# Attention and expert block on one core: two VectorE pieces split off to ScalarE and GpSimd, values product and first maximum chunk in other places of the PE order

## What was changed

ScalarE copies the inner masks MH out of MK, in two instructions of 64 partitions each, where VectorE compared them again. ScalarE copies the down product out of PSUM and GpSimd adds the residual, where VectorE did both in one instruction. On PE, the values product goes from behind PV to ahead of it, with a third VS buffer and another PSUM bank; x_turn goes ahead of the last score chunk, the first maximum chunk ahead of the second gate and up product, and the down product is split around a maximum chunk. On VectorE, the masked rows go ahead of the first transpose out of PSUM, the first statistics of the batch to come go to the start of the step, and the first two maxima go ahead of the hidden product. The spreading of the queries is split in two. Some of the order of the first batches is changed likewise.

```diff
--- before.py
+++ after.py
@@ -153,7 +153,7 @@
         R = [sb(f"R{p}", [P, NH, L // 4, 4], F16) for p in range(3)]
-        VS = [sb(f"VS{p}", [P, NT, NH, QR], F32) for p in range(2)]
+        VS = [sb(f"VS{p}", [P, NT, NH, QR], F32) for p in range(3)]
@@ -291,6 +291,7 @@
         s_yf = sem("s_yf")
+        s_yc = sem("s_yc")
         s_table = sem("s_table")
@@ -318,7 +319,7 @@
         def v_bank(bt):
-            return BC if bt.b < 2 else PO
+            return BC if bt.b < 2 else PO if bt.b == 2 else MX[0]
@@ -459,20 +460,20 @@
                     sp.wait_ge(s_r[bt.par], due)
-                sp.wait_ge(s_qa, bt.by(-2).count(1, 1))
+                sp.wait_ge(s_qa, bt.by(-2).count(2, 2))
                 for r in (0, 2):
...
             def step_all(trip, u):
-                cur, nxt3 = Batch(trip, u), Batch(trip, u + 3)
+                cur, nxt4 = Batch(trip, u), Batch(trip, u + 4)
                 load_m(cur, (2, 3))
...
                     store(late)
-                if nxt3.there():
-                    load_xf(nxt3)
+                if nxt4.there():
+                    load_xf(nxt4)
                 if cur.there():
@@ -506,6 +507,7 @@
             write_queries(x3)
+            load_xf(Batch(0, 5))
             load_keys(x3)
@@ -571,6 +573,8 @@
                 if n == 0:
+                    if bt.b > 2:
+                        pe.wait_ge(s_v, bt.count(1, 1))
                     pe.wait_ge(s_z[bt.par], bt.half(64, 64))
@@ -677,9 +681,9 @@
                 if half == 0:
-                    if bt.by(1).there() and bt.b > 0:
+                    if bt.b == 1:
                         pe.wait_ge(s_v, bt.by(1).count(1, 1))
-                    elif ends(bt):
+                    elif bt.b > 1:
                         pe.wait_ge(s_ot, bt.by(-1).count(2, 1))
@@ -693,7 +697,7 @@
                             h = 4 * (2 * half + gg) + j
-                            last = mm(pv_bank(bt, half)[32 * j:32 * j + 32, L * gg:L * gg + L], VS[bt.par][:, rt, h, :],
+                            last = mm(pv_bank(bt, half)[32 * j:32 * j + 32, L * gg:L * gg + L], VS[bt.b % 3][:, rt, h, :],
                                       PT[:, rt, h, :], start=rt == 0, stop=rt == NT - 1,
@@ -704,8 +708,10 @@
                     pe.wait_ge(s_rtmp, 6)
-                elif bt.b > 1:
+                elif bt.b == 2:
                     pe.wait_ge(s_ot, bt.by(-2).count(2, 1))
+                elif bt.b > 2:
+                    pe.wait_ge(s_tr, bt.by(-1).count(NCH, NCH - 1))
                 for t in range(NT):
@@ -798,6 +804,16 @@
+            def down_half(bt, t):
+
+                if not bt.there():
+                    return
+                if t == 0:
+                    pe.wait_ge(s_hm, bt.count(2, 2))
+                last = down_tile(bt, t)
+                if t == 1:
+                    last.then_inc(s_dn_full, 1)
+
             def down_last(t):
@@ -842,7 +858,7 @@
                 elif (due := bt.by(-1).count(1, 1)) is not None and not ends(bt):
-                    pe.wait_ge(s_yf, due)
+                    pe.wait_ge(s_yc, due)
                 for t in range(NT):
@@ -899,17 +915,17 @@
                 score_chunk(m1, 14)
+                x_turn(i2)
                 score_chunk(m1, 15)
-                x_turn(i2)
+                values(i1)
                 experts(m2)
...
                 pv(m1, 1)
-                values(i1)
                 gate_up(m2, 0)
                 project_qk(i2)
+                max_chunk(i1, 0)
                 gate_up(m2, 1)
-                max_chunk(i1, 0)
                 max_chunk(i1, 1)
@@ -929,8 +945,9 @@
                 score_chunk(i0, 8)
-                down(m2)
+                down_half(m2, 0)
                 max_chunk(i1, 9)
+                down_half(m2, 1)
                 x2_turn(m1)
@@ -1022,21 +1039,20 @@
             max_chunk(x2, 2)
+            project_out(x0)
             score_chunk(x1, 2)
...
             max_chunk(x2, 4)
-            project_out(x0)
-            for n in range(4, 9):
+            for n in range(4, 10):
                 score_chunk(x1, n)
...
             x2_turn(x0)
-            for n in range(9, 11):
-                score_chunk(x1, n)
-                max_chunk(x2, n + 1)
+            score_chunk(x1, 10)
+            max_chunk(x2, 11)
+            score_chunk(x1, 11)
             logits(x0)
-            score_chunk(x1, 11)
             max_chunk(x2, 12)
@@ -1133,17 +1149,17 @@
-            def spread_queries(bt):
+            def spread_queries(bt, s):
...
                     act.wait_ge(s_qzero, 2)
-                else:
+                elif s == 0:
                     act.wait_ge(s_qad[1 - bt.par], bt.by(-3).half(32, 32))
-                act.wait_ge(s_qk16, bt.count(2, 2))
-                copy(QA[:, :, :, 0:L].rearrange("p s a (x z) -> p s a x z", z=4)[:, :, :, :, 0],
-                     QK16[:, :, 0:L].rearrange("p s (x a) -> p s a x", a=4), ACT.Copy).then_inc(s_qa, 1)
+                act.wait_ge(s_qk16, bt.count(2, s + 1))
+                copy(QA[:, s, :, 0:L].rearrange("p a (x z) -> p a x z", z=4)[:, :, :, 0],
+                     QK16[:, s, 0:L].rearrange("p (x a) -> p a x", a=4), ACT.Copy).then_inc(s_qa, 1)
@@ -1215,12 +1231,12 @@
                     return
-                if bt.b < 2:
-                    act.wait_ge(s_ones, 2)
+                if bt.b < 3:
+                    act.wait_ge(s_ones, (2, 2, 3)[bt.b])
                 act.wait_ge(s_v_full, bt.count(1, 1))
-                if (due := bt.by(-2).count(2, 2)) is not None:
+                if (due := bt.by(-3).count(2, 2)) is not None:
                     act.wait_ge(s_pv_full, due)
-                copy(VS[bt.par][:, :, :, 0:C],
+                copy(VS[bt.b % 3][:, :, :, 0:C],
                      v_bank(bt)[:, 0:NT * D].rearrange("p (t h c) -> p t h c", t=NT, c=C), ACT.Copy).then_inc(s_v, 1)
@@ -1276,6 +1292,18 @@
+            def hidden_masks(bt):
+
+                if not bt.there():
+                    return
+                act.wait_ge(s_mk, bt.count(NE, NE))
+                if (due := bt.by(-1).count(2, 2)) is not None:
+                    act.wait_ge(s_hm, due)
+                for a in range(2):
+                    rows = slice(NI * a, NI * a + NI)
+                    copy(MH[rows, :, :], MK[rows, :, :].rearrange("p (e a) l -> p a e l", a=2)[:, a],
+                         ACT.Copy).then_inc(s_mh, 2)
+
             def weight_tanh(bt):
@@ -1291,6 +1319,17 @@
                 copy(RP1[:, :], REX[:, :], ACT.Copy, scale=0.5, bias=0.5).then_inc(s_rex, 1)
+
+            def result(bt):
+
+                if not bt.there():
+                    return
+                act.wait_ge(s_dn_full, bt.count(1, 1))
+                prev = Batch(bt.trip, bt.off - 2)
+                if (due := prev.half(16, 16)) is not None:
+                    act.wait_ge(s_y[prev.par], due)
+                copy(Y[bt.par][:, :, :], BB[:, 0:NT * D].rearrange("p (t d) -> p t d", t=NT),
+                     ACT.Copy).then_inc(s_yc, 1)
@@ -1333,6 +1372,7 @@
                 values(i1)
+                hidden_masks(m2)
                 qk(i2)
@@ -1343,12 +1383,14 @@
                 exps(i0, 5)
-                spread_queries(i2)
+                spread_queries(i2, 0)
                 exps(i0, 6)
+                spread_queries(i2, 1)
                 norm2(m1)
...
                 turned_x2(m1)
+                result(m2)
                 exps(i0, 9)
@@ -1384,7 +1426,8 @@
             exps(x0, 1)
-            spread_queries(x2)
+            spread_queries(x2, 0)
+            spread_queries(x2, 1)
             for n in range(2, 16):
@@ -1393,13 +1436,14 @@
             qk(x3)
-            for n in range(3, 7):
+            for n in range(3, 6):
                 exps(x1, n)
-            spread_queries(x3)
-            for n in range(7, 10):
+            spread_queries(x3, 0)
+            exps(x1, 6)
+            spread_queries(x3, 1)
+            for n in range(7, 11):
                 exps(x1, n)
             turned_x2(x0)
-            exps(x1, 10)
             exps(x1, 11)
@@ -1722,15 +1766,23 @@
+            def hidden_mask_second(bt):
+
+                if bt.there():
+                    hidden_mask_of(1)
+
             def hidden_mask_of(s):
...
+                if not bt.there():
+                    return
                 dve.wait_ge(s_ht, bt.count(1, 1))
                 dve.wait_ge(s_mh, bt.count(NE // 2, NE // 2))
-                dve.wait_ge(s_dn_full, bt.by(-1).count(1, 1))
+                if (due := bt.by(-1).count(1, 1)) is not None:
+                    dve.wait_ge(s_dn_full, due)
                 hidden_mask_of(0)
@@ -1767,6 +1819,7 @@
                 dve.wait_ge(s_dn_full, bt.count(1, 1))
+                dve.wait_ge(s_yf, bt.by(-1).count(1, 1))
                 prev = Batch(bt.trip, bt.off - 2)
@@ -1832,6 +1885,8 @@
                     dve.wait_ge(s_xm, due)
+                if (due := bt.by(-1).count(NE // 2, NE // 2)) is not None and not ends(bt):
```

(36 more changed lines are left out.)

## The program it belongs to

```python
def block(x):                                    # x: (16, 256, 128)
    h = layernorm(x)
    q, k, v = (heads(h @ W.T + b) for W, b in ((Wq, bq), (Wk, bk), (Wv, bv)))
    pos = dist_emb[clip(r - l, -64, 8) + 64]     # (256, 256, 8)
    s = (einsum('bhld,bhrd->bhlr', q, k) + einsum('bhld,lrd->bhlr', q, pos)) * 8 ** -0.5
    x = x + merge(softmax(s) @ v) @ Wo.T + bo
    h = layernorm(x)
    logits = h @ gate_w.T
    sel, rw = argmax(logits), sigmoid(max(logits))
    out = 0
    for e in range(8):
        xs = h * (rw * (sel == e))[:, None]
        out = out + (xs @ w_up[e].T) * silu(xs @ w_gate[e].T) @ w_down[e].T
    return x + out
```

## Where the time went without the edit

| | |
|---|---|
| median of 3 runs | 440.52 us (439.08 to 441.63) |
| the profiled execution | 440.31 us, span 438.5 us |
| mean granted TensorE clock | 0.988 of full speed |
| PE busy | 405.5 us, 92% |
| PEld busy | 355.0 us, 81% |
| DVE busy | 362.6 us, 83% |
| ACT busy | 263.3 us, 60% |
| POOL busy | 171.8 us, 39% |
| chain that ended last | PE 57%, DVE 30%, issue 7%, ACT 4% |
| DMA | 57.76 MB, 132 GB/s |

### Profiler output for the unedited kernel

How to read it: one execution, slowest core, us unless ns; L and a number is a source line. 1 busy time by engine, 2 the same in 40 slices (tenths; PEclk the granted TensorE clock), 3 DMA queues, 4 the chain that set the end, 5 groups by cost and what they waited for, 6 DMA issues and landing times.

```text
span 438.5 us, 18766 instructions
## 1 busy us (share of the span) xinstructions
PE 405.5 (92%) x7827; PEld 355.0 (81%) x7827; DVE 362.6 (83%) x966; ACT 263.3 (60%) x554; POOL 171.8 (39%) x306
## 2 busy tenths in 40 slices
PE   8898888999999999999999999999999999999856
PEld 3797777897979898897979798888979797988625
DVE  4888475898998888888988988888989979988775
ACT  7555566384848577484848586684848484656221
POOL 4669334270616253351717153442607160311010
PEclk9999998999999999999999999999999999999988
DMA  8311929358492919376584929284765739100000
GB/s 264 119 27 47 254 47 261 58 183 161 143 202 95 223 50 258 66 226 120 171 173 142 201 71 232 53 241 97 220 124 187 147 107 209 31 4 14 7 8 25
DMA packets 84276, 57.76 MB, mean 132 GB/s; under 512 B 7776, under 2 KB 76256, under 8 KB 84064
## 3 DMA queue, kind: packets, MB, share of 16 engines
q1 hardware_dynamic: 82848, 56.51, 50.9%
q10 hardware_dynamic: 1344, 0.06, 0.3%
HBM read 31.31 MB, written 24.77 MB: 128 GB/s over the span
## 4 chain that ended last, share of the span: by engine, by line
PE 57%; DVE 30%; issue 7%; ACT 4%; POOL 1%; DMA 1%; DVEq 0%; POOLq 0%; ACTq 0%
PE MX L558 10%; DVE MXR L1698 10%; PE SC L558 8%; PE MX L564 6%; PE SC L564 6%; DVE XM L1848 5%; DVE MK L1836 4%; PE BA L536 3%; PE BA L537 3%; PE BA L538 3%; ACT PT L1102 2%; DVE OT L1656 2%; PE BB L536 2%; DVE MH L1712 2%; PE BB L538 2%
## 5 line engine op out<-in xcount | busy, mean ns | idle before, releaser
L1698 DVE TRANSPOSE_TENSOR_REDUCE MXR<-MX 128x16 f32<-128x512 f32 x256 | 176.6, 704 | 38.4 <-PE MX L564 33.6
L1102 ACT ACTIVATE PT<-SC 128x512 f32<-128x512 f32 x248 | 142.0, 601 | 36.8 <-PE SC L564 34.0
L558 PE MATMUL MX<-Z,K 128*128 128x128 f16 (+1 forms) x1056 | 103.0, 218 | 7.8 <-DVE MXR L1698 3.4
L558 PE MATMUL SC<-Z,K 128*128 128x128 f16 x992 | 96.5, 218 | 1.7 <-ACT PT L1102 1.3
L558 PEld LDWEIGHTS MX<-Z,K 128*128 128x128 f16 x1056 | 65.1, 98 | 16.5 <-DVE MXR L1698 11.4
L564 PE MATMUL MX<-R,TZ 128*128 128x64 f16 x1354 | 69.7, 192 | 0.0
L558 PEld LDWEIGHTS SC<-Z,K 128*128 128x128 f16 x992 | 62.5, 98 | 6.1 <-ACT PT L1102 4.5
L564 PE MATMUL SC<-R,TZ 128*128 128x64 f16 x1270 | 65.5, 192 | 0.0
L2034 POOL TENSOR_SCALAR OC<-OC 128x256 f16<-128x256 f32 x14 | 5.7, 408 | 135.4 <-DVE OC L1681 135.4
L564 PEld LDWEIGHTS MX<-R,TZ 128*128 128x128 f16 x1354 | 56.8, 97 | 0.0
L564 PEld LDWEIGHTS SC<-R,TZ 128*128 128x128 f16 x1270 | 53.5, 98 | 0.0
(11 more groups left out here) (277 smaller groups left out, 872.1 us busy)
## 6 DMA issues: line engine op xcount, KB each, us to landing
turned_q<-QA SPq DMA_DIRECT2D x28, 512.0 KB, 4.4
R<-turned_q SPq DMA_DIRECT2D x56, 256.0 KB, 5.6
K<-wide_k SPq DMA_DIRECT2D x14, 384.0 KB, 6.5
flat_q<-QK SPq DMA_DIRECT2D x28, 128.0 KB, 2.0
Z<-flat_q SPq DMA_DIRECT2D x56, 64.0 KB, 3.7
wide_k<-QK SPq DMA_DIRECT2D x14, 192.0 KB, 2.0
XF<-in_x SPq DMA_DIRECT2D x16, 128.0 KB, 4.4
XB<-in_x SPq DMA_DIRECT2D x16, 128.0 KB, 4.3
```

Of the source, the lines that this page charges most:

```text
L558: last = mm(o[:, :, split:QR], keys_of, moving[:, :, split:QR], start=g == 0 and not split, stop=g == NG - 1 and not groups, skip_group_ch ...
L1102: copy(PT[:, rt, :, QR * lb:QR * lb + QR], score_bank(bt, n)[:, :].rearrange("p (h l) -> p h l", h=NH), ACT.Exp, scale=SCALE).then_inc(s_e ...
L1698: v.tensor_reduce(MXR[:, rt, :].rearrange("p (j g b) -> p g j b", j=4, b=8)[:, :, :, lb], MX[n % 2][:, :].rearrange("p (h l) -> p h l", l= ...
```

## A guess before measuring

PE sets the pace, together with VectorE where PE waits for it. Terms of 0.65 + 0.2 + 0.1 - 0.2 = 0.75 us a step, over 13 steps 9.8 us, take 440.5 to about 431 us, range 424 to 438.

## On the chip

The kernel now needs 0.78% more time.

The kernel after takes 445.18 us (median of 20 runs, 441.26 to 450.07), beside 441.66 us of the kernel before (20 runs, 439.08 to 443.44). The ratio is 1.0078, 95% interval 1.0060 to 1.0097: slower by 0.8%, where 431 us had been forecast. It also varies more from run to run. Its run of 450.07 us counts as slow and is left out of the ratio; without it the range ends at 447.30 us.

A forecast was written before the change was run, and what follows sets the result against it.

The forecast's parts named there:

- the gain that the prediction had counted right: Ahead of the first gate and up product: masks and transpose leave VectorE's path, product starts about 0.65 us earlier each step.
- The step that failed: First maximum on VectorE runs during the second gate and up product instead of behind it, perhaps 0.2 us more a step.
- the 0.2 us that the prediction had set aside: On ScalarE, the result's copy and split spreading of queries fall among the exponentials and may give back 0.2 us a step.
- the forecast 9.8: Total gain in us claimed over the 13 repeated steps, at 0.75 us a step.
- The strongest way to the other side: ScalarE's 2.6 us more a step delays exponentials by 0.9 us, leaving about 443 us; chance of slower 0.08.

## Review

### Why the prediction was wrong

It forecast 431 us (424 to 438), 0.75 us less in each of 13 steps. Measured: 445.18 us beside 441.66, 0.8% slower than before.

**The main cause.** The first maximum chunk now stands in front of the second gate and up product, and its input R, the queries that SyncE writes to DRAM and reads back, often has not landed. PE runs its instructions in order, so it stands still, with the gate and up product behind the chunk. With that wait taken away, and R in this one chunk replaced by a constant tile of the same shape, the kernel took 437.74 us instead of 445.18. With the chunk put behind the product again (and the hidden product between the first two maxima) it took 438.96, with all the work added to ScalarE and GpSimd still in place. And this swap alone, made on the kernel before, took it from 441.78 to 447.9 us. In the old order PE came to the chunk about 7.65 us behind the start of PV, and none of the repeated steps showed a wait; in the new one it comes 5.60 us behind. Of these 2.05 us, 0.73 are the gain that the prediction had counted right and 1.32 the swap. R's last load landed 3.7 to 6.7 us behind PV in 13 steps of the kernel before (mean 5.6) and 5.1 to 6.9 us in those of the kernel after (mean 5.8), so it is PE that came earlier, and hardly R that came later. In 11 of the 13 steps of the kernel after the chunk started 0.20 us behind that landing, at 5.6 to 7.1 us.

**The step that failed.** The prediction said that the first maximum would run during the second gate and up product and gain 0.2 us a step. It priced only what VectorE gets out of it, and asked neither whether what the chunk reads has arrived at the earlier time, nor who waits for the product that now stands behind it. ScalarE takes the gate and up result, and behind it a chain over VectorE and GpSimd to the second layer norm and the exponentials leads to the next PV, beside the chain of the chunks and maxima. In the kernel before the two were nearly equal: GpSimd's rows for the second layer norm were ready only 0.25 us before PE turned them. Putting the chunk first brings the first maximum forward and puts off the gate and up result by the chunk. With the swap alone, in a step without a wait, ScalarE took the result at 8.32 instead of 7.85 us behind PV, and the step grew from 24.26 to 24.67 us: 0.41 us lost where 0.2 were to be gained. That loss went through VectorE, not through GpSimd, whose rows were still ready 0.25 us before PE turned them: in its fixed order VectorE has the hidden product between the first and the second maximum, it stood idle for 1.59 us until ScalarE's part of the hidden product was there, and the second maximum started 0.41 us later. The change puts the second maximum ahead of the hidden product, and in its steps without a wait the chain runs through GpSimd instead. There gain and loss about cancel: steps of 23.98 us with the chunk early and no wait, 24.05 with the chunk late.

**What was right.** Inner masks and the first transpose out of VectorE's path, and the values ahead of PV, were to bring the first gate and up product forward by about 0.65 us. It came forward by 0.73, from 4.32 to 3.59 us behind PV.

**What was too large all the same.** Those 0.73 us were counted in full as step time. With the chunk out of the way ScalarE took the result only 0.56 us earlier, as the second product starts at 5.74 us behind PV, just after VectorE's second masked rows end at 5.68. The second layer norm's rows X2T came 0.52 us earlier (18.57 to 18.05). From there to the next PV it was 6.00 us instead of 5.69, so that the step shrank by only 0.21. Of the 0.31 us given back, ScalarE's copy of the result was 0.21: with the result on VectorE again, beside the chunk put back, the stretch was 5.79 us and the step 23.84. That is the size of the 0.2 us that the prediction had set aside for ScalarE's copy and the split spreading. The last 0.10 us were not taken apart; PE has the values product in that stretch now, which may be it, but this was not tried. The best kernel here, with chunk and result put back, took 437.19 us against 441.52 of before, 4.3 us less, 0.42 us a step: not half of the forecast 9.8. So even with the swap undone the gain was under half of the forecast: the first gate and up product came forward by 0.73 us, and the step shrank by 0.42.

**The strongest way to the other side** was named as ScalarE's added load, to 443 us. That was not the way: with all of that load in place and the chunk behind the product the kernel took 438.96 us, less than before. One part of the load, the result's copy, does cost 0.2 us a step. With the result put back on VectorE alone the total did not show it, 445.51 us beside 445.18, as the waits for R were 9.2 us in that trace instead of 7.4.

**Where the evidence was.** The timeline of the kernel before shows SyncE's four loads of R issued late:

```profile
219.38 2.96 SPq L407 DMA_DIRECT2D R<-turned_q  x4
```

The next PV starts at 222.31 us. One such load took 3.8 to 7.4 us from issue to landing. The last is issued at 221.85, so by that range it lands between 225.6 and 229.3 us; in this step it landed at 228.5. The chunk started at 229.96 in the old order, and in the new one PE comes to it at 222.31 + 5.60 = 227.9, within that range. In 8 of 13 steps of the kernel before, R landed later than 5.4 us behind PV, too late for a chunk that is to start at 5.60. A DMA that lands in time has no entry in the list of waits, so slack of this kind must be worked out from issue and landing.

Why R lands later in one step than in the next was not settled. In the stretch from PV to the chunk, DMA is busy throughout (the packets that start in it take 1.04 of the time of the 16 engines, in the kernel after from 224.22 to 230.45 us), and stores, input loads and the small loads of maxima, from SyncE and ScalarE, fall in it. The Trainium skill, "DMA: Bandwidth & Descriptors", section "Issuing engines are not separate DMA queues", says that DMAs started by different engines end up on the same 16 DMA engines and interleave. The trace agrees in so far as a row of maxima of 2 KB took 4.6 us (median) to land from ScalarE's queue and 4.3 from SyncE's.

### What to carry to other kernels

Before work is moved ahead in an in-order queue, list all that it waits for, DMA landings too, with their latest time over all steps: an input that shows no wait today may have only a microsecond of slack. A gain elsewhere in the step uses up the same slack, so two good moves can add up to a wait. Then look for the chain that is second longest, not only for the one that ends last, and price a swap in both; and where a wait of changing length hides a cost, compare the steps that did not wait, or the stretch of the step behind the wait.

### What the runs showed of the hardware

- The landing time of one kind of DMA, 256 KB from DRAM, ranges from 4.1 to 8.0 us (median 5.7) within one execution of the kernel after. Ten steps in a row of the kernel before, which do not meet it, repeat within 0.02 us (24.25 to 24.27); the steps of the kernel after differ by over 1 us (24.01 to 25.13).
- Splitting ScalarE's spreading copy of the queries in two costs 0.2 us: two instructions of 797 ns (mean) instead of one of 1385. Both read and write every fourth float16 element; 128 x 256 of them take longer than a copy of 128 x 512 without gaps, 597 ns. A copy of 64 partitions x 1024 float16 took 1048 ns, as the estimate of 1.1 us from a 128 x 512 copy of 597 ns said.
